# The first half's fp8 rounding, bias and residual moved to VectorE, and its last layer ahead of the last second layer

## What was changed

VectorE makes the first half's last two rounding operations at the head of step 14, ahead of the low part of layer 1 of unit 15, and the bias and residual of that half: the bias after the add of unit 14, the residual after the rounding of the second half. The rounding of the fp8 weights (seven small operations), and in step 13 the quotient, exponent and rounder, stand ahead of the low part of layer 2 instead of behind it. ScalarE makes the quotient's part and the NaN marks between the two relus of layer 2 instead of ahead of them, and scales the first half's result before the relus of unit 15. TensorE makes the first half's last layer before layer 2 of unit 15. GpSimd has no work left after the weights' preparation, and the store of the first half waits for VectorE's later residual.

```diff
-            pool.wait_ge(qr_ready, 1)
-            pool.tensor_tensor(q_s[:, 0, :], q_v[:, 0, :], q_r[:, 0, :], ALU.add).then_inc(qs_ready, 1)
-            pool.wait_ge(qs_ready, 1)
-            pool.tensor_tensor(cond_q[:, 0, :], q_s[:, 0, :], q_r[:, 0, :], ALU.subtract).then_inc(cond_q_ready, 1)
-
-            pool.wait_ge(ffn_bias_loaded, 16)
-            pool.wait_ge(y_bf_ready[0], 1)
-            y_part, x_part, bias = out_parts(*PIECES[0][:3])
-            link(pool.tensor_tensor(y_part, y_part, bias, ALU.add))
-            pool.tensor_tensor(x_part, x_part, y_part, ALU.add).then_inc(y_out_ready[0], 1)
...
+                    if m == 0 and between is not None:
+                        between()
...
-                if s == FIRST_END + 2:
-                    act.wait_ge(scales_ready, 2)
-                    act.wait_ge(cond_ready, 1)
-                    act.activation(q_a[:, 0, :], cond_out[:, 0, :], ACT.Copy, scale=inv_lo[:, 0:1]).then_inc(qa_ready, 1)
-                if s == FIRST_END + 3:
-                    nan_marks(*PIECES[0])
-                relu2(s)
+                relu2(s, {FIRST_END + 2: first_quotient, FIRST_END + 3: first_marks}.get(s))
                 high2(s)
+            scaled_result(*PIECES[0])
...
-            scaled_result(*PIECES[0])
...
+                if s == FIRST_END + 3:
+
+                    dve.wait_ge(qr_ready, 1)
+                    dve.tensor_tensor(q_s[:, 0, :], q_v[:, 0, :], q_r[:, 0, :], ALU.add).then_inc(qs_ready, 1)
+                    dve.wait_ge(qs_ready, 1)
+                    dve.tensor_tensor(cond_q[:, 0, :], q_s[:, 0, :], q_r[:, 0, :], ALU.subtract).then_inc(cond_q_ready, 1)
                 h1_low(s + 1)
-                units = MIXES.get(s, [s - 2])
-                if s != FIRST_END + 2:
-                    for r in units:
-                        mix(r)
-                h2_low(s)
-                if s != FIRST_END + 2:
-                    for r in units:
-                        add(r)
+                units = MIXES.get(s, [s - 2] if s != FIRST_END + 2 else [])
+                for r in units:
+                    mix(r)
                 if s == FIRST_END + 1:
                     dve.wait_ge(k_v_ready, 1)
...
                     rounder(q_m[:, 0, :], q_r[:, 0, :]).then_inc(qr_ready, 1)
+                h2_low(s)
+                for r in units:
+                    add(r)
...
             add(U - 2)
+            first_y, first_x, bias = out_parts(*PIECES[0][:3])
+            dve.wait_ge(ffn_bias_loaded, 16)
+            dve.wait_ge(y_bf_ready[0], 1)
+            dve.tensor_tensor(first_y, first_y, bias, ALU.add).then_inc(first_biased, 1)
             last_low(1)
...
-            dve.wait_ge(ffn_bias_loaded, 16)
+            dve.wait_ge(first_biased, 1)
+            dve.tensor_tensor(first_x, first_x, first_y, ALU.add).then_inc(y_out_ready[0], 1)
...
+            pe.wait_ge(k_q_ready, 1)
+            pe.wait_ge(warm_ready, 2)
+            pe.wait_ge(h1_ready, U * MT)
+            last_layer(*PIECES[0])
+
             s = U - 1
             layer2(s, (0,))
             layer3(s - 1)
             layer2(s, (1,))
-
-            pe.wait_ge(k_q_ready, 1)
-            pe.wait_ge(warm_ready, 2)
-            pe.wait_ge(h1_ready, U * MT)
-            last_layer(*PIECES[0])
```

More of the change, by code:

```diff
@@ L242, in adaln_ffn @@
         y_out_ready = [sem("y_out_ready0"), sem("y_out_ready1")]
+        first_biased = sem("first_biased")
         stored = sem("stored")
@@ L412, in relu1, with relu2 @@
                 act.activation(h1_hi[:, slot, :, :], h1[:, slot, :, :], ACT.Copy).then_inc(h1_hi_ready, 1)
-            def relu2(s):
+            def relu2(s, between=None):
                 e, slot = UNITS[s][0], s % 2
@@ L454, in scaled_result, with first_quotient, first_marks @@
                     .then_inc(y_bf_ready[h], 1)
+            def first_quotient():
+                act.wait_ge(scales_ready, 2)
+                act.wait_ge(cond_ready, 1)
+                act.activation(q_a[:, 0, :], cond_out[:, 0, :], ACT.Copy, scale=inv_lo[:, 0:1]).then_inc(qa_ready, 1)
+            def first_marks():
+                nan_marks(*PIECES[0])
             for s in range(2, U - 1):
                 relu1(s + 1)
-                if s == FIRST_END + 2:
-                    act.wait_ge(scales_ready, 2)
-                    act.wait_ge(cond_ready, 1)
-                    act.activation(q_a[:, 0, :], cond_out[:, 0, :], ACT.Copy, scale=inv_lo[:, 0:1]).then_inc(qa_ready, 1)
-                if s == FIRST_END + 3:
-                    nan_marks(*PIECES[0])
-                relu2(s)
+                relu2(s, {FIRST_END + 2: first_quotient, FIRST_END + 3: first_marks}.get(s))
                 high2(s)
+            scaled_result(*PIECES[0])
             s = U - 1
```

## The computation

```python
gate_w = softmax(xn @ wg_W + wg_b + (genre_embed @ gg_W + gg_b))
cw = sum(one_hot(topk_i) * topk_w)                     # top 2 of 8
h1 = relu(einsum('bsh,ehm->bsem', x, W1) + b1)
h2 = relu(einsum('bsem,emn->bsen', h1, W2) + b2)
out_e = einsum('bsen,enh->bseh', h2, W3) + b3
c = einsum('bseh,bse->bsh', out_e, cw).astype(bfloat16)
x_q = (c / s_in).astype(float8_e4m3fn)
k_q = (kernel / s_k).astype(float8_e4m3fn)
x = x + ((x_q @ k_q * (s_in * s_k)).astype(bfloat16) + bias)
```

## The kernel as it stood

| | |
|---|---|
| profiled execution | 115.56 us |
| span of its trace | 113.8 us |
| busy over the span: TensorE, VectorE, ScalarE, GpSimd | 88%, 77%, 74%, 59% |
| chain that ended last, by engine | TensorE 57%, VectorE 22%, ScalarE 9%, issue 4% |
| GpSimd's q_s and cond_q operations (L387, L389) | 94.47 to 96.67 us, 96.75 to 98.97 us |
| GpSimd's bias and residual operations (L394, L395) | 103.34 to 104.58 us, 104.66 to 105.88 us |
| VectorE's residual for 256 columns (L721), GpSimd idle | 0.43 us |
| store of the first half (256 KB), of a piece (128 KB), issue to landing | 2.0 us, 1.7 us |

### Profiler output for the unedited kernel

One profiled execution on the slowest core, in us unless ns is written; L12 is line 12 of the kernel. 1 busy time (PEld: TensorE's weight loads), 2 busy tenths in 40 slices (PEclk: granted clock), 3 DMA queues, 4 the chain that ended last, 5 costly groups with the idle time before them and its releaser, 6 DMA issues.

```text
span 113.8 us, 1441 instructions
## 1 busy us (share of the span) xinstructions
PE 100.2 (88%) x445; PEld 77.4 (68%) x445; DVE 87.2 (77%) x131; ACT 84.1 (74%) x117; POOL 67.3 (59%) x86
## 2 busy tenths in 40 slices
PE   5899999799999999999999999999999996792130
PEld 2457877588887888878888788887888774581020
DVE  1589999794674649799999866666669578999962
ACT  4369599967979788888888888888884899444430
POOL 7739349999999999999975988200000007706200
PEclk9999999999999999999999999999999999999755
DMA  3467402314898257318800000000000000000202
GB/s 118 125 194 188 145 0 69 114 19 148 299 382 262 72 150 213 95 51 214 340 0 0 0 0 0 0 0 6 0 0 0 0 0 0 0 0 0 92 0 92
DMA packets 8470, 9.64 MB, mean 85 GB/s; under 512 B 1632, under 2 KB 7048, under 8 KB 8464
## 3 DMA queue, kind: packets, MB, share of 16 engines
q1 hardware_dynamic: 8336, 9.56, 27.0%
q0 software_dynamic: 128, 0.00, 0.1%
HBM read 9.01 MB, written 0.56 MB: 84 GB/s over the span
## 4 chain that ended last, share of the span: by engine, by line
PE 57%; DVE 22%; ACT 9%; issue 4%; SPq 2%; DMA 2%; DVEq 0%; ACTq 0%
PE z L760 10%; PE z L759 9%; PE z L758 9%; PE z L744 4%; PE z L743 4%; PE z L747 4%; DVE h_lo L515 3%; ACT h L419 3%; PE y L790 3%; PE misc L790 3%; PE misc L792 2%; PE y L792 2%; PE misc L791 2%; PE y L791 2%; DMA rms_col<-in_L_cond_rms_w_dram 2%
## 5 line engine op out<-in xcount | busy, mean ns | idle before, releaser
L329 POOL TENSOR_TENSOR w_lo<-w_raw,w_hi 128x256 fp32r<-128x256 f32 (+1 forms) x23 | 29.0, 1264 | 7.0 <-ACT w_hi L402 5.4
L515 DVE TENSOR_TENSOR h_lo<-h,h_hi 128x1024 fp32r<-128x1024 f32 x15 | 20.8, 1390 | 9.5 <-ACT h_hi L425 9.5
L509 DVE TENSOR_TENSOR h_lo<-h,h_hi 128x1024 fp32r<-128x1024 f32 x16 | 21.3, 1331 | 7.9 <-ACT h_hi L412 7.9
L419 ACT ACTIVATE h<-z,bias_cols 128x512 f32<-128x512 f32 x30 | 20.0, 680 | 6.8 <-PE z L760 6.0
L409 ACT ACTIVATE h<-z,bias_cols 128x512 f32<-128x512 f32 x32 | 20.8, 686 | 4.1 <-PE z L747 4.1
L758 PE MATMUL z<-h_hi,w_hi 128*128 128x512 f32 x56 | 22.3, 398 | 1.0 <-DVE h_lo L509 1.0
L760 PE MATMUL z<-h_lo,w_hi 128*128 128x512 f32 x56 | 22.3, 397 | 0.0
L759 PE MATMUL z<-h_hi,w_lo 128*128 128x512 f32 x56 | 22.2, 396 | 0.0
L339 POOL CAST w_hi<-w_raw 128x256 fp32r<-128x256 f32 (+1 forms) x19 | 18.5, 971 | 1.9 <-PE misc L792 1.9
L412 ACT ACTIVATE h_hi<-h 128x1024 fp32r<-128x1024 f32 x16 | 17.0, 1062 | 0.5
L425 ACT ACTIVATE h_hi<-h 128x1024 fp32r<-128x1024 f32 x15 | 15.9, 1062 | 0.4
(11 more groups left out here) (152 smaller groups left out, 159.8 us busy)
## 6 DMA issues: line engine op xcount, KB each, us to landing
cw_bc<-cw_rows SPq DMA_DIRECT2D x8, 512.0 KB, 5.1
w_raw<-in_L_cond_W_dram SPq DMA_DIRECT2D x16, 128.0 KB, 2.8
w_raw<-in_L_cond_W_dram SPq DMA_DIRECT2D x8, 256.0 KB, 3.1
x_tok<-in_x_dram SPq DMA_DIRECT2D x2, 256.0 KB, 2.9
out_dram<-x_tok SPq DMA_DIRECT2D x1, 256.0 KB, 2.0
out_dram<-x_tok SPq DMA_DIRECT2D x2, 128.0 KB, 1.7
bias_rows<-in_L_cond_b_dram SPq DMA_DIRECT2D x2, 8.0 KB
k_raw<-in_L_ffn_kernel_dram SPq DMA_DIRECT2D x1, 32.0 KB, 2.8
```

The costliest lines, as they stand in the source:

```text
L329: pool.tensor_tensor(w_lo[l][:, e % SLOTS, :, :], w_raw[l][:, e % 2, :, :], w_hi[l][:, e % SLOTS, :, :].bitcast(F32), ALU.subtract).then_i ...
L419: act.activation(h2[:, slot, m, :], z2[m][:, :], ACT.Relu, bias=bias_col(2, e, m)).then_inc(h2_ready, 1)
L509: dve.tensor_tensor(h1_lo[:, slot, :, :], h1[:, slot, :, :], h1_hi[:, slot, :, :].bitcast(F32), ALU.subtract).then_inc(h1_lo_ready, 1)
L515: dve.tensor_tensor(h2_lo[:, slot, :, :], h2[:, slot, :, :], h2_hi[:, slot, :, :].bitcast(F32), ALU.subtract).then_inc(h2_lo_ready, 1)
```

## A guess before measuring

From unit 13 on VectorE and ScalarE, not TensorE, were taken to bound the kernel. Last low parts 1.9 us plus end 0.5 us made 2.4 us off 116.66: 114.3, stated as 114.2 us, range 112.8 to 116.0.

## On the chip

The edit saved 2.6% of the run time.

The changed kernel took 112.99 us (median of 11 runs, 112.62 to 114.92) against 115.87 us for the kernel before (median of 10 runs). The ratio is 0.9742, with a 95% interval of 0.9727 to 0.9758: 2.99 us less by this ratio, 2.88 us by the two medians. Some executions of either kernel took nearly 2 us longer than the rest (four of the 11 after, two of the 10 before, one of these among the two runs ahead of the prediction), and the ratio compares the others. The times of before shown ahead of the prediction came from two runs, whose median was 0.8 us higher.

A forecast was written before the change was run, and what follows sets the result against it.

The forecast's parts named there:

- TensorE not the bound from unit 13 on: From unit 13 on, the chain of waits was said to run through VectorE and ScalarE, which the change rearranges.
- The weights' rounding in VectorE's wait: Before unit 12's low part: 1.44 us of fp8 weights' rounding moved into a 0.92 us wait advances unit 11's mix about 0.9 us.
- A relu in ScalarE's wait: ScalarE idled 2.07 us before q_a; with a relu in that gap too, ScalarE is some 1.5 us earlier.
- The chain up to layer 3 of unit 14: Layer 1's low part of unit 15, and layer 3 of unit 14 likewise, were estimated to come 1.4 us earlier.
- The add beside GpSimd: Unit 12's add on VectorE took 1.78 us beside GpSimd's 2.22 us operation, 0.68 alone; 1.1 us was to go.
- What I took off: Deducted from the add's 1.1 us: about 0.4 us for VectorE's new bias, another 0.2 us for ScalarE's later-ending relus.
- the last low parts come 1.9 us earlier: VectorE's last low parts: about 1.9 us earlier, from the 1.4 us shift and the add's gain less bias and relus.
- The end: Two last cond_out operations lose perhaps 0.5 us with GpSimd silent; the residual's 0.7 us fits VectorE's 0.8 us scaling wait.
- The strongest way to slower: First half's store delays the last ones by 2.0 us, residual's 0.7 us unhidden, only 1.1 us gained: 118.3 us.
- a rival, that GpSimd only harms the last sums: Bias and residual back on GpSimd from 96.2 us would cost nothing: 112.6 us, up to 0.3 us faster; no chance given.

## Afterwards

### Why the prediction was right, and where its sizes were off

The forecast was 114.2 us, 2.4 us less, in a range of 112.8 to 116.0 us; the kernel took 112.99 us, 2.99 us less than the 115.87 us of before.

**The main cause.** It is the order in which VectorE and ScalarE work around the end of the first half. With these orders alone, and GpSimd and the last layer as before, the kernel took 114.03 us: 1.83 of the 2.99 us. Taking GpSimd out on top of that, with the last layer early, gives the other 1.16 us (ratio 0.9842 to 0.9742). Taking GpSimd out without the orders gave nothing over all runs (ratio 1.0015, interval 0.9971 to 1.0058), and 0.6 us in the faster four of its ten runs. So the two parts are not independent: the same removal of GpSimd is worth more once the orders stand.

**TensorE not the bound from unit 13 on: right for the kernel before.** I said that the chain of waits runs through VectorE and ScalarE there. The chain that ended last leaves TensorE at 81.9 us, and TensorE waited for VectorE 1.00 us at 94.6 us and 0.72 us at 97.2 us. The change took these waits away: TensorE now works on up to 99.9 us with no wait in the profile, and the last chain leaves it there.

**The weights' rounding in VectorE's wait: right.** I said that 1.44 us of small operations, moved into a wait of 0.92 us, advance the mix of unit 11 by about 0.9 us. It came 1.01 us earlier, and with that rounding alone put back the kernel lost 0.94 us.

**A relu in ScalarE's wait: right.** I said that with a relu in its gap ScalarE is some 1.5 us earlier. One of two relus moved into the gap, and what is left of the pair's 1.25 us is 0.67 us, 0.58 us less. With ScalarE's two small operations alone put back ahead of the relus, the kernel lost 0.66 us, and its last residual came 0.56 us later in the trace.

**The chain up to layer 3 of unit 14: too small.** I said that the low part of layer 1 of unit 15, and layer 3 of unit 14 with it, come 1.4 us earlier. That low part came 1.74 us earlier, and the low part that releases layer 3 of unit 14 came 1.59 us earlier, which is the sum of the two effects above in the traces, 1.01 + 0.58 us: from the first half's sum on ScalarE works without a gap up to the high part that this low part waits for. The two rounding operations that VectorE took over (0.68 and 0.69 us) cost nothing there. Against the kernel with the orders alone they put the low part of layer 1 of unit 15 off by 0.34 us, but VectorE then waits 0.56 us for ScalarE in place of 0.78, and the low part of layer 2 of unit 14 starts 14.06 us after unit 13's in both.

**The add beside GpSimd: right in size.** It went from 1.78 to 0.68 us. But the cause is not only that GpSimd is silent: in the kernel with the orders alone, GpSimd still did the rounding, had finished by 94.75 us, and the add at 96.18 us took 0.69 us. The orders by themselves had moved it clear, and the last low parts came 2.48 us earlier there. What GpSimd then cost was the end, where its bias and residual stretched two operations of VectorE from 0.42 us each to 1.26 and 0.86 us, 1.28 us in all. In the kernel before the same two took 0.54 and 0.87 us, 0.57 us too much. So the orders alone brought GpSimd's last two operations squarely onto these two.

**What I took off: too much.** For the bias I took 0.4 us, and it cost 0.33 us (100.61 to 100.94). For ScalarE's last relus I took another 0.2 us. That wait exists where the bias is not in its place: with the orders alone the second of the last unit's low parts starts 0.82 us after the add ahead of it (99.55 to 100.37), just behind the relu's end at 100.34 us, where 0.61 us is the step without a wait (102.20 to 102.81 in the kernel before). But the bias fills it: in the changed kernel the relu ended at 100.77 us, before VectorE came to need it at 100.94. The two stand in the same place, and I added them. VectorE did wait 0.17 us for the next relu, ahead of the third low part, and that cost nothing: the first weighing of the end starts 1.00 us after the second low part with and without it (102.81 to 103.81 before, 100.94 to 101.94 after). So the term that was mis-sized is "the last low parts come 1.9 us earlier": they came 1.59 + 1.10 - 0.33 = 2.36 us earlier by the parts, and 2.35 us by the traces, 0.2 us of it missed up to layer 3 of unit 14 and 0.3 us in what I took off.

**The end: right.** I gave 0.5 us for the two second-half sums; the gain grew there from 2.35 to 2.91 us, 0.56 us. The residual's 0.69 us fit the wait for the last scaling, of which 0.16 us stayed. The last residual started 2.98 us earlier, and the stores behind it took no longer: the 256 KB store landed in 2.0 us and the 128 KB ones in 1.7 us in both profiles. The strongest way to slower, a late first store that holds up the others, did not occur.

**The base.** The two runs of before had a median of 116.66 us, 0.8 us above the later 115.87 us. So the 1.2 us of error in the time (114.2 against 112.99) is 0.8 us of base and 0.5 us of gain left out (2.88 us by the medians against 2.4), less 0.1 us of rounding: 2.4 us off 115.87 would have been 113.5 us. More than half of the error was in the base, which says nothing of the mechanism.

**How VectorE and GpSimd get in each other's way.** In three traces, a VectorE operation with two inputs in SBUF that met a GpSimd operation ended at a fixed time after it: 0.28 or 0.29 us for 256 columns, four times (104.87 after 104.58, 106.16 after 105.88, 103.22 after 102.94, 104.51 after 104.23), and 0.54 to 0.56 us for 512 columns, three times (99.51 after 98.97, 98.00 after 97.45, 99.59 after 99.03). That is one behind the other, not both at half speed; the lag is 0.12 to 0.14 us less than the operation took alone (0.42 and 0.68 us). It holds the other way round too: GpSimd's rounding operations took 2.2 us when a low part of VectorE was running, and ended 1.14 or 1.15 us after it, four times (96.67 after 95.53, 98.97 after 97.82, 92.51 after 91.36, 94.75 after 93.60), while its bias and residual took 1.15 to 1.24 us for the same 512 columns when they came first. The Trainium skill says the same in "SBUF — State Buffer", section "SBUF: two separate sides": the port pair that the two engines share is an exclusive lock, held for the whole instruction, between a GpSimd operation that reads SBUF and a VectorE operation with two SBUF inputs. The traces agree, by the numbers above.

This also decides a rival, that GpSimd only harms the last sums. With bias and residual put on GpSimd at 96 us, where they end over 10 us before the kernel does, the kernel should have lost nothing. It lost 0.83 us: adds of 0.68 us took 1.65 and 0.89 us.

**The early last layer.** Put back behind the last second layer, the kernel took 113.02 us, ratio 0.9743 against 0.9742 (interval 0.9713 to 0.9773). It made room for the bias on VectorE, but no time that the runs show.

### What to carry to other kernels

Before moving work off a slow helper engine, look for a wait on the receiving engine, and move small independent operations into it: here that order was worth 1.83 us by itself, and the move without it nothing over all runs and 0.6 us in the faster four of ten. An idle GpSimd is not a free one: a 1.2 us operation in its idle time cost VectorE up to 1 us (an add of 0.68 us took 1.65) on the chain that sets the end, so judge it by what VectorE runs beside it. When reading a gain from two traces, take off the offset that is there before the first changed operation, here 0.48 us.

### What the runs showed of the hardware that was not expected

With GpSimd out and the orders as before, the same kernel gave two groups of times 1.1 us or so apart: 115.08 to 115.30 us at a mean granted clock of 0.971 to 0.979, and 116.16 to 116.63 us at 0.956 to 0.959. In the profiled execution, of the first group, TensorE waited 1.22 us at 94.8 us and 0.57 us at 96.6 us, and its clock stayed at full speed (2.4 GHz) up to 107 us, after only 0.2 us of work since 104.6 us; the changed kernel has no such waits in that stretch. The kernel before has two of much the same size, 1.00 and 0.72 us, and of its 13 runs taken beside these none had a mean clock under 0.961, and nine lie within 115.56 to 115.94 us. In which stretch the slower group lost its clock, and whether these waits are what started it, stays open: no trace of such an execution was taken. A lower mean alone does not make a kernel slow, for the kernel before took 115.76 us at 0.961 and 115.56 us at 0.975.

GpSimd's wait is not shown as idle time: it stands inside the operation's duration, 2.2 us in place of 1.15 to 1.24 us. The same goes for VectorE's 1.78 us add, which takes 0.68 us alone.
